# Attention on one core: softmax denominators through transfers, and the causal mask of some blocks of maxima added on VectorE

**Profiler page.** One profiled execution on the slowest core, in us unless ns is written; L12 is line 12 of the kernel. 1 busy time (PEld: TensorE's weight loads), 2 busy tenths in 40 slices (PEclk: granted clock), 3 DMA queues, 4 the chain that ended last, 5 costly groups with the idle time before them and its releaser, 6 DMA issues. The chain is left out here.

```text
span 3800.7 us, 50188 instructions
## 1 busy us (share of the span) xinstructions
PE 3140.5 (83%) x18724; PEld 1407.5 (37%) x18724; DVE 2517.8 (66%) x3970; ACT 1752.6 (46%) x2747; POOL 672.3 (18%) x404
## 2 busy tenths in 40 slices
PE   6873337888888888888888886999999999999998
PEld 2321113444444444444444442333333333333333
DVE  3884434777767776777777675666666666666666
ACT  4653540444434444434444343555555555555554
POOL 0000003122221222211222211122222122122221
PEclk8986665999999999999999997999999999999999
DMA  3216754344433444333444333000001000000110
GB/s 116 87 61 170 188 144 86 54 80 81 80 63 62 79 81 78 71 65 70 80 81 81 68 58 68 23 23 23 23 23 28 26 23 23 23 23 23 29 31 12
DMA packets 87741, 238.30 MB, mean 63 GB/s; under 512 B 24704, under 2 KB 24704, under 8 KB 84204
## 3 DMA queue, kind: packets, MB, share of 16 engines
q1 hardware_dynamic: 87212, 233.66, 27.9%
q10 hardware_dynamic: 288, 1.44, 0.1%
HBM read 105.25 MB, written 81.87 MB: 49 GB/s over the span
## 5 line engine op out<-in xcount | busy, mean ns | idle before, releaser
L1270 DVE TENSOR_REDUCE a_maxima<-psum 128x1 f32<-128x512 f32 (+4 forms) x1353 | 822.6, 643 | 312.0 <-PE psum L1382 160.7
L1226 ACT ACTIVATE a_probs<-psum 128x516 f32<-128x516 f32 (+5 forms) x1152 | 628.1, 596 | 816.9 <-PE psum L1405 426.1
L1720 ACT ACTIVATE e_gate<-psum,unscale 128x512 f32<-128x512 f32 (+2 forms) x712 | 486.2, 686 | 602.3 <-PE psum L1962 592.5
L1962 PE MATMUL psum<-e_halves,w 128*128 128x512 f16 (+2 forms) x2846 | 726.7, 381 | 19.0 <-ACT e_gate L1720 19.0
L1855 DVE SCALAR_TENSOR_TENSOR e_hidden<-psum,unscale,e_gate 128x512 f32<-128x512 f32 (+2 forms) x711 | 528.1, 745 | 258.9 <-PE psum L1962 192.4
L1378 PE MATMUL psum<-a_split 96*128 96x512 bf16 (+3 forms) x1584 | 471.7, 341 | 104.4 <-DVE a_maxima L1270 92.8
L1962 PEld LDWEIGHTS psum<-e_halves,w 128*128 128x128 f16 (+2 forms) x2846 | 287.2, 107 | 501.9 <-issue 216.9
L1405 PE MATMUL psum<-a_biased 99*128 99x258 bf16 (+5 forms) x2304 | 418.2, 279 | 24.4 <-ACT a_probs L1226 17.6
L1972 PE MATMUL psum<-e_hidden,late 128*64 128x512 f32 (+1 forms) x1048 | 344.8, 629 | 62.9 <-DVE e_hidden L1855 62.5
L1177 POOL TENSOR_TENSOR a_qk<-a_by_cos,a_by_sin 96x1026 f32<-96x1026 f32 x34 | 80.2, 2358 | 1340.7 <-DVE a_x L1332 1284.5
L1423 PE MATMUL psum<-a_probs,a_values 128*32 128x258 f32 (+4 forms) x4608 | 311.3, 387 | 0.0
(11 more groups left out here) (231 smaller groups left out, 3832.6 us busy)
## 6 DMA issues: line engine op xcount, KB each, us to landing
a_biased<-a_split SPq DMA_DIRECT2D x33, 1154.2 KB, 9.6
a_split<-scratch_parts SPq DMA_DIRECT2D x204, 128.2 KB, 4.7
scratch_parts<-a_parts SPq DMA_DIRECT2D x34, 577.1 KB, 3.6
a_split<-scratch_parts SPq DMA_DIRECT2D x204, 64.1 KB, 5.0
a_hn<-scratch_hn SPq DMA_DIRECT2D x35, 256.5 KB, 5.9
e_x<-scratch_x SPq DMA_DIRECT2D x17, 513.0 KB, 4.3
e_h<-scratch_h SPq DMA_DIRECT2D x17, 513.0 KB, 5.1
a_z<-scratch_z SPq DMA_DIRECT2D x33, 256.5 KB, 4.7
```

Of the source, the lines that this page charges most:

```text
L1226: act.activation(pr[(2 * x + half) % RING][0:keys, :, 0:n], psum[0:keys, b:b + 2, 0:n], ACT.Exp, scale=HD ** -0.5)\
L1270: dve.tensor_reduce(to, got, AX_X, ALU.max).then_inc(max_taken, 1)
L1720: act.activation(gate[y % GATE_RING][0:held, :], bank[A_BANKS[y % 2]][0:held, :], ACT.Silu, scale=chip.unscale[0:held, 0:1]).then_inc(gate ...
L1962: ins = pe.matmul(to[0:held, :], weights[:, at:at + held], cut(halves[slot][b], c), start=part == 0, stop=part == 1)
```

**Starting point.**

| what | value |
|---|---|
| median of 3 runs | 3799.0 us (3797.8 to 3802.45) |
| the profiled execution, its own time | 3802.52 us |
| its span in the profile | 3800.7 us |
| attention (first to last row maxima) | 619.1 to 2322.4 us of the span |
| whole span, busy: TensorE, VectorE, ScalarE, GpSimd | 83%, 66%, 46%, 18% |
| 1703.2 to 1754.8 us, about one image: busy TensorE, VectorE, ScalarE | 43.42, 37.77, 21.36 us of 51.60 |
| the granted clock of TensorE in that stretch | 1.00 |
| 700 to 2300 us, the reciprocals of the denominators, L1316 and L1319 (four shapes) | 82.5 + 81.8 + 30.1 + 28.1 = 222.5 us |
| whole span, VectorE on 128x512 float32 from PSUM, two full inputs: L1865, L1855 | 690, 745 ns each |

**Task.**

```python
scores = jnp.einsum('bhtd,bhsd->bhts', q, k) / jnp.sqrt(jnp.float32(HD))
causal = jnp.tril(jnp.ones((Tx, Tx), dtype=bool))
scores = jnp.where(causal[None, None], scores, jnp.float32(-1e+30))
att = jax.nn.softmax(scores, axis=-1)
y = jnp.einsum('bhts,bhsd->bhtd', att, v).transpose(0, 2, 1, 3).reshape(Bx, Tx, Cx)
x = x + y @ wo.T
```

**Patch.**

1. The matmul that spreads the denominators is gone. Each chunk's denominators, 4 rows of 384, are packed by a transfer into 128 rows of 12, inverted there, stored to DRAM, and loaded again, each row of 384 to 32 partitions. The copies of the sums have two buffers instead of one.
2. The steps at a chunk's end have new places: inverting, multiplying and the output matmul come several sets after the chunk's last values, and those of the third chunk in the next image's turn.
3. Of the 41 items of maxima of an image, the 16 with one head and a diagonal block lose the matmul that adds the mask. VectorE adds it from a constant in the same instruction that takes the maximum. (The 16 other masked blocks, in items of several heads, keep the matmul.)
4. SyncE issues transfers in a new order, GpSimd's split begins after the last "turn" of its image, and steps for images past the last are left out.

```diff
+LAGGING = ("invert", "norm", "output")
+END_OF_CHUNK = {1: [("invert", 2)], 4: [("norm", 2)], 5: [("output", 2), ("invert", 0)], 8: [("norm", 0)],
+                9: [("output", 0)], 11: [("invert", 1)], 14: [("norm", 1)], 15: [("output", 1)]}
+TURN_AT = {3: 0, 6: 1, 7: 2, 10: 3, 12: 4, 13: 5}
...
     for t in range(N_SETS):
-        step = later.pop(0) if later else []
-        order += [x for x in step if x[0] != "norm"] + [("scores", t)]
+        ends = END_OF_CHUNK.get(t, ())
+        order += [x for x in ends if x[0] == "output"] + [("scores", t)]
...
         order += items[:1]
-        order += [x for x in step if x[0] == "norm"]
...
+        order += [x for x in ends if x[0] != "output"]
...
     return order + [("values", x) for x in after[N_SETS]] + [("gather", 2), ("project_v", 0)]
...
+            def turn_denominators(m, c):
+
+                n = m.times(3, c)
+                sp.wait_ge(unnormed_ready, START + n + 1)
+                sp.dma_start(den[:, :], unnormed[n % 2][HD:P:32, :]).then_inc(den_loaded, 16)
+                rows_dram = dram["recip"].tensor
+                sp.wait_ge(inverted, START + n + 1)
+                sp.dma_start(bass.AP(rows_dram, 0, [[12, P], [1, 12]]), den_recip[:, :]).then_inc(recip_stored, 16)
+                sp.wait_ge(recip_stored, START + 16 * (n + 1))
+                if n > 0:
+                    sp.wait_ge(y_ready, START + n)
+                sp.dma_start(recip[:, :], bass.AP(rows_dram, 0, [[384, NH], [0, 32], [1, 384]])).then_inc(recip_loaded, 16)
...
-                    sp.wait_ge(shared_read, START + now.times(len(SHARED), PROLOGUE_SHARED))
-                    load_z(soon)
-                    load_hn(last)
-                    copy_biased(soon)
-
-                    sp.wait_ge(max_scores, START + soon.times(N_MAX))
-                    sp.wait_ge(biased_loaded[later.slot], START + later.of_slot(16))
-                    lay_out_split(later)
-                    place_shift(soon, use(now, ("shift_rows", 0)))
...
+                    if last.number < images:
+                        sp.wait_ge(v_ready, START + now.times(1, 2))
+                        sp.wait_ge(shared_read, START + use(soon, "turn", 5))
+                        load_hn(last)
+                    if soon.number < images:
+                        sp.wait_ge(scores, START + now.times(2 * N_SETS))
+                        copy_biased(soon)
+                    if now.number > 0:
+                        earlier = turn_images(i, k - 1)[0]
+                        turn_denominators(earlier, 2)
+                        store_x2(earlier)
+                        if soon.number < images:
+                            load_z(soon)
+                    else:
+                        load_z(soon)
+                    turn_denominators(now, 0)
+                    if later.number < images:
+                        lay_out_split(later)
+                    turn_denominators(now, 1)
+                    if soon.number < images:
+                        place_shift(soon, use(soon, "shift_rows", 0))
...
-                dve.tensor_reduce(to, got, AX_X, ALU.max).then_inc(max_taken, 1)
+                if diagonal_alone(q):
+                    dve.tensor_tensor_reduce(allowed[m.times(N_MAX, q) % 2][:, 0:n], got, causal[:, 512 - n:512], 1.0, -3e38,
+                                             ALU.add, ALU.max, mx[:, part, col:col + 1]).then_inc(max_taken, 1)
+                else:
+                    dve.tensor_reduce(to, got, AX_X, ALU.max).then_inc(max_taken, 1)
...
+                if kind == "invert":
+                    dve.wait_ge(den_loaded, START + 16 * (n + 1))
+                    if n > 0:
+                        dve.wait_ge(recip_stored, START + 16 * n)
+                    dve.reciprocal(den_recip[:, :], den[:, :]).then_inc(inverted, 1)
+                elif kind == "norm":
+                    dve.wait_ge(recip_loaded, START + 16 * (n + 1))
+                    dve.wait_ge(unnormed_ready, START + n + 1)
+                    dve.tensor_tensor(y[:, 0:w], unnormed[n % 2][:, 0:w], recip[:, 0:w], ALU.mult).then_inc(y_ready, 1)
...
-                    diagonal = first + n == P * (tile + 1)
+                    diagonal = first + n == P * (tile + 1) and not diagonal_alone(q)
...
-                        elif kind == "denominators":
-                            w = Q_CHUNKS[x][1] - Q_CHUNKS[x][0]
-                            pe.wait_ge(unnormed_ready, START + now.times(3, x + 1))
-                            pe.wait_ge(shared_read, START + at - 1)
-                            pe.matmul(shared[:, 0:w], chip.const(C_DEN), unnormed[:, 0:w], start=True, stop=True)\
-                              .then_inc(shared_ready, 1)
```

More of the change, by code:

```diff
@@ L913, with diagonal_alone @@
 N_MAX, N_SETS = len(MAX_ITEMS), len(SETS)
+def diagonal_alone(q):
+    tile, _, heads, first, n, _ = MAX_ITEMS[q]
+    return tile < TILES and heads == 1 and first + n == P * (tile + 1)
 LAST_SET = [max(t for t, x in enumerate(SETS) if x[0] == c) for c in range(3)]
@@ L926, in value_turns @@
     return turns
+LAGGING = ("invert", "norm", "output")
+END_OF_CHUNK = {1: [("invert", 2)], 4: [("norm", 2)], 5: [("output", 2), ("invert", 0)], 8: [("norm", 0)],
+                9: [("output", 0)], 11: [("invert", 1)], 14: [("norm", 1)], 15: [("output", 1)]}
+TURN_AT = {3: 0, 6: 1, 7: 2, 10: 3, 12: 4, 13: 5}
 def attention_order():
-    order, maxima, later, turns = [], 0, [], 0
+    order, maxima = [], 0
     after = value_turns()
     for t in range(N_SETS):
-        step = later.pop(0) if later else []
-        order += [x for x in step if x[0] != "norm"] + [("scores", t)]
+        ends = END_OF_CHUNK.get(t, ())
+        order += [x for x in ends if x[0] == "output"] + [("scores", t)]
         until = min(N_MAX, -(-N_MAX * (t + 1) // (N_SETS - 2)))
@@ L939, in attention_order @@
             if x in LAST_SET:
-                c = LAST_SET.index(x)
-                order.append(("gather", c))
-                later = [[("denominators", c), ("norm", c)], [], [("output", c)]]
+                order.append(("gather", LAST_SET.index(x)))
         items = [("max", q) for q in range(maxima, until)]
         order += items[:1]
-        order += [x for x in step if x[0] == "norm"]
-        if not step and t >= 3 and turns < 5:
-            order.append(("turn", turns))
-            turns += 1
+        order += [x for x in ends if x[0] != "output"]
+        if t in TURN_AT:
+            order.append(("turn", TURN_AT[t]))
         order += items[1:]
@@ L954, in attention_order, with owner, image_steps, shared_uses @@
         maxima = until
[L955 to L959, removed]
+    return order + [("values", x) for x in after[N_SETS]] + [("gather", 2), ("project_v", 0)]
 ORDER = attention_order()
-SHARED_KINDS = ("turn", "shift_rows", "denominators", "output")
-SHARED = [x for x in ORDER if x[0] in SHARED_KINDS]
+SHARED_KINDS = ("turn", "shift_rows", "output")
 PROLOGUE_SHARED = 3 * 6 + 1
+def owner(image, kind, x):
+    if kind in LAGGING:
+        return image - 1 if x == 2 else image
+    return image + {"max": 1, "shift": 1, "shift_rows": 1, "project_v": 2, "turn": 3}.get(kind, 0)
+def image_steps(image, images):
+    return [(kind, x) for kind, x in ORDER if 0 <= owner(image, kind, x) < images]
+def shared_uses(images):
+    uses, n = {(m, "turn", c): 6 * m + c + 1 for m in range(3) for c in range(6)}, PROLOGUE_SHARED
+    uses[0, "shift_rows", 0] = PROLOGUE_SHARED
+    for m in range(images):
+        for kind, x in image_steps(m, images):
+            if kind in SHARED_KINDS:
+                n += 1
+                uses[owner(m, kind, x), kind, x] = n
+    uses[images - 1, "output", 2] = n + 1
+    return uses
 class Image:
@@ L1024, in attend @@
         shift_row = sb("shift_row", P, BF16)
-        unnormed, recip, y = sb("unnormed", 384), sb("recip", 384), sb("y", 384)
+        unnormed = [sb(f"unnormed{k}", 384) for k in range(2)]
+        recip, y = sb("recip", 384), sb("y", 384)
+        den, den_recip = sb("den", 384 // 32), sb("den_recip", 384 // 32)
         x2 = sb("x2", TP)
+        allowed, causal = [sb(f"allowed{k}", 512) for k in range(2)], sb("causal", 512)
         MAX_BANKS, SCORE_BANKS, SUM_BANK, SHARED_BANK = (0, 1), (2, 4), 6, 7
@@ L1051, in attend, with use @@
         unnormed_ready = sem("unnormed_ready")
-        recip_ready = sem("recip_ready")
+        den_loaded, inverted = sem("den_loaded"), sem("inverted")
+        recip_stored, recip_loaded = sem("recip_stored"), sem("recip_loaded")
         y_ready = sem("y_ready")
         x2_stored = sem("x2_stored")
-        NSPLIT, NSHIFT, SHIFT_DMAS, N_CLEARED = 5, 5, 2 * 16, 11
-        def use(image, step):
-            return image.number * len(SHARED) + (PROLOGUE_SHARED + SHARED.index(step) + 1)
+        NSPLIT, NSHIFT, SHIFT_DMAS, N_CLEARED = 5, 5, 2 * 16, 13
+        uses = shared_uses(images)
+        def use(image, kind, x):
+            return uses[image.number, kind, x]
```

(83 more changed lines are left out.)

8 lines of the change are left out of this document (6 added, 2 removed).

**Effect.** The kernel now needs 10.7% more time.

The changed kernel took 4207.6 us (median of 4 runs, 4191.8 to 4209.2) against 3798.4 us of the kernel before: a ratio of 1.107, with an interval of 1.104 to 1.109. It is 409 us slower. The profiled execution took 4209.19 us, its span is 4207.4 us.

The account below looks back on a forecast made before the run. It took TensorE and VectorE to hold each other up in attention through two banks of maxima. From 3799 us it took 93 us (2.9 x 32 images) and 15 us for left-out steps: about 3690 us, range 3560 to 3815.

Parts of the forecast that it names:

- the 42 us that an image without new waits was to take: Attention, per image: 51.4 us less the removed work, plus the added maxima, gives about 42 us before any new waits.
- GpSimd's work at its new place: GpSimd's split beside VectorE's steps at the image's end: the prediction has no term for it.
- the clock after a wait: TensorE's granted clock after idle time in attention: the prediction has no term for it.
- 7.2 us of reciprocals: VectorE in attention: removing reciprocals, each half 1.35 us, saves 7.2 us per image, during which TensorE soon lacks free banks.
- 2 for the matmul: TensorE in attention: removing the matmul in front of the reciprocals saves some 2 us per image.
- 1 to 2 for the mask matmuls: TensorE in attention: removing 16 mask matmuls, 0.225 us each at most and mostly overlapped, saves 1 to 2 us per image.
- 2 for the chain: End of each image in attention: the chain there gets shorter by about 2 us.
- The new waits: VectorE at inversions, until packing transfers land: 3, 2 and 1.5 us per image after the banks absorb some, giving 48.5 us.
- The way to slower: Small transfers queue fully; VectorE stands 4.5, 4 and 4 us: 54.5 us an image, about 3883 us; chance of slower 0.21.
- The maxima masked on VectorE: VectorE in attention: two-input maxima, priced by a similar addition of 690 ns against 682 ns, cost under 1 us per image.
- Steps left out for images past the last: End of attention: leaving them out saves some 20 us, less 5 us for the last chunk's transfers, so 15 us.

Follow-up runs that it names:

- the run with 55.1 us: Changed kernel with packing issued first, GpSimd's split after the shift, later places at the chunk's end, and layout loads behind the second chunk's reciprocals: 3868.4 us, ratio 1.020.
- the single edit: Changed kernel with only GpSimd's split of queries and keys moved to begin after VectorE's five shift steps: 3974.7 us, ratio 1.046.
- Two edits that brought 233 and 166 us alone: Changed kernel with GpSimd's split after the shift (3974.7 us), or with each packing issued ahead of the large transfers (4042.0 us); with both, 4011.8 us.

**Why the prediction was wrong.**

It forecast about 3690 us, faster by 108 us, and the kernel became 409 us slower. An image of attention was to take 48.5 us instead of some 52; it took 66.0.

The main cause of the measured outcome is that the change makes VectorE stand at new places, in a list whose steps TensorE waits for. The larger share comes from GpSimd. Its split of queries and keys came to lie beside VectorE's small steps at the image's end, so that steps of 0.2 us took 0.6 to 1.9 us in the mean and TensorE stood there 4.6 us per image instead of 1.5. With the split alone put behind these steps the kernel took 3974.7 us instead of 4207.6. The second share comes from transfers. The packing of the denominators stands behind large ones, and VectorE stood 295.6 us for it and 25.4 us for the reciprocals on their way back, 10 us per image. With the split late, and the order of transfers and the places of the multiplications mended so that these waits fell to 56 us in all, it took 3868.4. TensorE's lower clock after such waits is a part of both: 64 matmuls without use in its wait at the image's end, which kept the clock up and repaired little else, brought 72 us.

Three steps of the prediction failed: the 42 us that an image without new waits was to take, GpSimd's work at its new place, put at nothing, and the clock after a wait, put at nothing.

- **An image without new waits, 42 us.** As to VectorE the sum was right: 0.23 us for an inversion instead of two of 1.35 us. But no run came near 42. With the waits for transfers under 1 us per image, an image still took 55.1 us, 3 us more than in the kernel before. The items that the prediction lists (7.2 us of reciprocals, 2 for the matmul, 1 to 2 for the mask matmuls, 2 for the chain, less under 1 added) give 38 to 40 us from 51.4, and why it says 42 is not told. It also did not ask what 42 us needs: by its own rows TensorE worked 43.42 us per image at full clock, and with the listed matmuls gone some 40 were left, so it would have had to be busy for about 95% of the time instead of 84%. In the run with 55.1 us VectorE's work had fallen to 32.3 us per image from 37.6, but TensorE's had not, 45.1 us against 44.5, at a mean clock of 0.87 against 0.98. How much of the missing 13 us is the clock, and how much the new order of steps, stays open.
- **GpSimd's work at its new place, not in the sum.** It was listed as part of the change and costed at nothing. A cast took 1876 ns for 182, and it stands on the path between two images: the shift must be ready before TensorE goes on. That is the largest term, up to 233 us by the single edit. The rest of that path was not shortened either. From the transposition of the shift to the first maxima of the next image it took 8.4 us, against 7.8 us before, though the matmul and the reciprocals of the denominators had gone from it: at 0.50 of the clock the projection of the values took 3.82 us instead of 2.02.
- **The new waits, put at 3, 2 and 1.5 us per image for the third, first and second chunk after what the banks absorb.** The mechanism was right: the trace shows each packing behind just the transfers that were named. In the image looked at VectorE stood 2.73, 2.53 and 3.31 us, and TensorE behind them 1.35, 1.77 and 3.12. That is 6.2 us against 6.5, so the size was about right as standing time, though the order was the reverse. What the sum left out is what follows: after the second and third of these waits TensorE was granted 0.50 to 0.60 instead of 1.00 for some microseconds, and 16 matmuls of values took 1.91 us instead of 1.08. On the whole 226 us less of VectorE's waits, with the split already late, brought 106 us; how these divide between standing and clock was not tried.
- **The way to slower (fully queued transfers, 3883 us).** It had the direction and the transfers. Its waits, 12.5 us an image, were longer than the 8.6 measured, and it was still 325 us short, since it built on the same 42 us and had neither the clock nor GpSimd.
- **The maxima masked on VectorE.** Priced at under 1 us more of VectorE per image, and near nothing in all. Measured 684 ns plus a read of 81 ns, against 682, so 1.3 us per image; alone, this part made the kernel about 11 us slower.
- **Steps left out for images past the last, 15 us.** The traces give about 6. From the start of the last image's own turn (a store of the shift row) to the first step of the experts it takes 94.6 us, against 100.3 before. The 31 periods ahead of it take 65.7 us each against 52.3, which is 415 us more, and the two together make the difference that was measured. How much the last turn would have taken with these steps was not tried.

What stays open is the rest: the best variant is still 2% slower than the kernel before. Its trace shows TensorE idle 2.6 us at the image's end and at half its clock for 12 us after it, and multiplications of 384 columns that take twice their time beside GpSimd. That this is the whole of the rest was not tried.

**What to carry to other kernels.**

Work taken off an engine and given to transfers is cheap only if every hop has room, both in the consumer's fixed order and in the issuing engine's. Go through each hop, and ask which large transfer stands before it, and what the engine that waits holds up. When a change moves GpSimd's work in time, look what VectorE does from SBUF at the new place. And price an idle time of TensorE with what follows it, at the clock that the trace shows after such idle times. Before an image is credited with all the work that goes, ask what share of the new time the other engine would have to be busy.

**What the hardware showed that was not expected.**

- A VectorE step on 33 columns from SBUF stands until GpSimd's running instruction ends: 2.06 and 2.02 us for steps of 0.20 and 0.18, the second of them a plain cast with one input. A maximum from PSUM, with the mask from SBUF as second input, kept 0.68 us beside GpSimd.
- Adding and taking the maximum in one instruction costs two on VectorE: the instruction itself (684 ns at 512 columns, a plain maximum 677) and a read of the accumulator of 81 ns.
- A store of 128 x 12 numbers took 1.4 us with nothing in front of it and 5.9 us behind twelve loads of 64 and 128 KB. The Trainium skill, page DMA: Bandwidth & Descriptors, section "Queues, rings and completion order", says that a DMA engine consumes the descriptors of a ring in order; that agrees with 5.9 against 1.4 us.
- Two edits that brought 233 and 166 us alone brought 196 together. Each also moved what the other repairs: with the packing first, the cast was back at 182 ns, and with both, the store of the reciprocals came behind the layout loads.
